# Routed tiles: where TensorE's sequencer reads each tile's expert number

### What does this kernel compute?

```python
out = jnp.zeros_like(xf)
for e in range(E):
    out = out + cw[:, e:e + 1] * _mlp(xf, gate_w[e], up_w[e], down_w[e])
moe = out.reshape(B, S, H)
```

### Which lines change?

In each pair of tiles the three reads at the top become one. The odd tile's own number `here` is still read ahead of everything. The number of the tile before is read inside the odd tile, behind its gate product; the number of the tile after is read behind its up product and returned, so that the even tile gets both of its numbers in registers. The pairs that are written out are changed alike. The number of reads stays three per pair; no matmul, wait or DMA is added or taken away.

```diff
-            def turn_of(n, u, e_before, e, first=False, last=False):
+            def turn_of(n, u, here, before=None, after=None):
                 pe.wait_ge(xT_ready, n + 1)
-                if not first:
+                if before is not None:
                     pe.wait_ge(act_ready, n)
-                up(ps_g[u], 0, e, u).then_inc(g_done, 1)
-                if not first:
+                up(ps_g[u], 0, here, u).then_inc(g_done, 1)
+                e_before = expert_of(n - 1) if before is True else before
+                if before is not None:
                     turn_mid(n - 1, 1 - u)
-                up(ps_u[u], 1, e, u).then_inc(u_done, 1)
-                if not last:
+                up(ps_u[u], 1, here, u).then_inc(u_done, 1)
+                e_after = expert_of(n + 1) if after else None
+                if after is not None:
                     turn_x(n + 1, 1 - u, 8 * (n + 1 - (1 - u)) + 16)
-                if not first:
+                if before is not None:
                     if not isinstance(n, int) or n > 1:
                         pe.wait_ge(y_ready, n - 1)
                     down(n - 1, e_before)
+                return e_after
 
             def two_tiles(i):
-                before, here, after = expert_of(2 * i - 2), expert_of(2 * i - 1), expert_of(2 * i)
-                turn_of(2 * i - 1, 1, before, here)
-                turn_of(2 * i, 0, here, after)
+                here = expert_of(2 * i - 1)
+                after = turn_of(2 * i - 1, 1, here, before=True, after=True)
+                turn_of(2 * i, 0, after, before=here, after=False)
...
-            before, here, after = expert_of(N - 3), expert_of(N - 2), expert_of(N - 1)
-            turn_of(N - 2, 1, before, here)
-            turn_of(N - 1, 0, here, after, last=True)
+            here = expert_of(N - 2)
+            after = turn_of(N - 2, 1, here, before=True, after=True)
+            turn_of(N - 1, 0, after, before=here)
             turn_mid(N - 1, 0)
```

More of the change, by code:

```diff
@@ L1581, in _ @@
             turn_x(0, 0, 16)
-            turn_of(0, 0, None, expert_of(0), first=True)
+            turn_of(0, 0, expert_of(0), after=False)
             two_tiles(1)
```

### What does the profiler show before the change?

How to read it: one execution, slowest core, us unless ns; L and a number is a source line. 1 busy time by engine, 2 the same in 40 slices (tenths; PEclk the granted TensorE clock), 3 DMA queues, 4 the chain that set the end, 5 groups by cost and what they waited for, 6 DMA issues and landing times. The chain is left out here.

```text
span 3466.6 us, 72626 instructions
## 1 busy us (share of the span) xinstructions
PE 2999.4 (87%) x27712; PEld 1666.6 (48%) x27713; DVE 1422.7 (41%) x3112; ACT 961.4 (28%) x2547; POOL 813.3 (23%) x770
## 2 busy tenths in 40 slices
PE   5999999966999999999999999999899978007698
PEld 3666666643443444344444444458655545006454
DVE  4666666653232323223222222344222226996311
ACT  2555555532111111111111111121122226652111
POOL 1100000000222222222222222242344423004243
PEclk9999999977999999999999999999999989558699
DMA  6000000003000000000000000041122244105143
GB/s 217 23 22 22 22 22 22 22 5 122 23 17 23 17 17 22 16 23 17 23 17 23 17 23 16 23 173 45 39 42 42 42 90 124 55 0 178 53 113 72
DMA packets 81230, 163.26 MB, mean 47 GB/s; under 512 B 12056, under 2 KB 54936, under 8 KB 76408
## 3 DMA queue, kind: packets, MB, share of 16 engines
q1 hardware_dynamic: 56472, 106.67, 9.8%
q0 software_dynamic: 21360, 37.53, 5.0%
q10 hardware_dynamic: 3184, 15.86, 1.2%
HBM read 119.63 MB, written 40.37 MB: 46 GB/s over the span
## 5 line engine op out<-in xcount | busy, mean ns | idle before, releaser
L909 PE MATMUL gru_ps_rz<-whh,scratch 128*32 128x512 f32 x6400 | 707.4, 594 | 0.0
L675 POOL TENSOR_TENSOR scratch<-scratch 128x1024 f32<-128x1024 f32 (+3 forms) x246 | 367.6, 1519 | 820.8 <-DVE stat L689 695.9
L909 PEld LDWEIGHTS gru_ps_rz<-whh,scratch 128*32 128x32 f32 x6400 | 197.8, 110 | 452.0 <-issue 452.0
L914 PE MATMUL gru_ps_n<-whh,scratch 128*32 128x256 f32 x6400 | 363.6, 379 | 0.0
L841 DVE TENSOR_TENSOR scratch<-scratch,gru_state 128x256 f32<-128x256 f32 x100 | 47.0, 470 | 661.1 <-ACT scratch L870 661.1
L524 PE MATMUL att_turned<-ident,att_probs 100*121 100x100 f32 x1536 | 273.3, 288 | 31.0 <-ACT att_probs L357 25.1
L914 PEld LDWEIGHTS gru_ps_n<-whh,scratch 128*32 128x32 f32 x6400 | 208.0, 110 | 180.0 <-issue 59.8
L524 PEld LDWEIGHTS att_turned<-ident,att_probs 100*121 100x121 f32 x1536 | 213.5, 186 | 164.4 <-issue 130.6
L428 DVE TENSOR_REDUCE att_neg_max<-att_score 100x1 f32<-100x361 f32 x512 | 248.2, 526 | 57.6 <-PE att_score L516 57.5
L357 ACT ACTIVATE att_probs<-att_score,att_neg_max 100x361 f32<-100x361 f32 x512 | 261.3, 569 | 9.8 <-DVE att_neg_max L428 9.8
L870 ACT ACTIVATE scratch<-gru_ps_rz 128x512 f32<-128x512 f32 x100 | 59.7, 597 | 720.1 <-PE gru_ps_rz L909 720.1
(11 more groups left out here) (369 smaller groups left out, 4359.9 us busy)
## 6 DMA issues: line engine op xcount, KB each, us to landing
table<-in_w SPq DMA_DIRECT2D x16, 1024.0 KB, 6.8
states<-gru_state SPq DMA_DIRECT2D x100, 128.0 KB
scratch<-states SPq DMA_DIRECT2D x25, 512.0 KB, 3.6
whh<-in_whhT POOLq DMA_DIRECT2D x8, 1536.0 KB, 17.3
att_c_in<-in_ctxT SPq DMA_DIRECT2D x32, 363.0 KB, 2.9
dist_ctx<-in_ctxT SPq DMA_DIRECT2D x32, 363.0 KB, 5.6
align_ctx<-in_ctx_rows SPq DMA_DIRECT2D x32, 363.0 KB
whh<-in_guT ACTq DMA_DIRECT2D x8, 1024.0 KB, 11.8
```

What stands on the lines that cost most here:

```text
L675: done = nc.gpsimd.tensor_tensor(last.prod[:, row:row + rows, :], a, b, ALU.mult)
L909: last = nc.tensor.matmul(ps_rz[quarter(q), :], stateT[c % 2][:, quarter(c // 2)], rz_columns(whh, c, q), start=False, stop=(c == GC - 1))
L914: last = nc.tensor.matmul(ps_n[quarter(q), 0:GQ], stateT[c % 2][:, quarter(c // 2)], n_columns(whh, c, q), start=(c == 0), stop=(c == GC - 1))
```

### What were the times without the change?

| | |
|---|---|
| median of 3 runs | 3467.62 us (3458.16 to 3470.05) |
| profiled execution, its own time | 3468.27 us |
| its span, first to last instruction | 3466.6 us |
| PE busy in the span | 2999.4 us (87%) |
| DVE, ACT, POOL busy | 1422.7, 961.4 and 813.3 us |
| first routed tile's gate product | 2465.36 us after the span's start |
| last routed tile's down product begins | 2822.70 us |
| next PE work (stage of distances) | 2844.47 us |

### Did it help?

Faster: a run takes 0.59% less time than it did.

| | before | after |
|---|---|---|
| median of 7 runs | 3463.3 us (3458.16 to 3470.05) | 3446.68 us (3430.37 to 3448.98) |
| profiled execution, its own time | 3468.27 us | 3446.68 us |
| its span | 3466.6 us | 3445.0 us |
| PE busy in the span | 2999.4 us | 2992.4 us |
| from tile 1's gate product to tile 56's | 342.69 us | 320.20 us |

The ratio of the times over all runs is 0.9941, with a 95% interval of 0.9923 to 0.996: 0.4 to 0.8% faster, some 14 to 27 us. The two medians alone give 0.9952, inside that interval. The forecast was 3445 us, 1.7 under the median, and faster by more than 0.3%.

The account below looks back on a forecast made before the run. PE bounds the stage, idling at the loop's top behind three reads. 22.1 us for 26 crossings plus 0.38 at the exit, less 0.2 in the tail, is 22.3 off the 3467.62 median: 3445 us, range 3435 to 3458.

Parts of the forecast that it names:

- The sum: Whole stage: 22.1 us from 26 loop crossings plus 0.38 at the loop's exit, 22.5 us saved.
- the listed idle time: PE's 26 "issue" waits ahead of the gate product in the loop: 15.3 us together, 0.59 each, against a true 0.85.
- the count of tiles by 5.82: Tile 1 to 56: 342.69 us measured against 55 undisturbed tiles of 5.82, 320.1, so an excess of 22.6 us.
- Where the product would be ready: Loop's top: with two of three reads gone, the sequencer has the gate product ready 1.47 us sooner, at 2608.7.
- The deadline: Even-to-odd crossing: PE wants the gate product's first weights 0.21 us ahead of its start, at 2609.23.
- the third rival: Loop's top: the one read left takes as long as two; 0.2 + 0.10 us a crossing stays, 3453 us; chance 0.04.
- the gap of 0.75: Even-to-odd crossing at the loop's top: gate product could start at 2609.44 but starts at 2610.19, 0.75 us lost.
- The cover of the moved reads: Odd tile, behind gate and up products: reads of 0.73 us cost nothing, PE having enough work queued ahead.
- the slower rival: Odd tile: the moved reads stop the array, costing 1.46 us a pair to save 0.85; 3484 us; chance 0.04.
- POOL's scatter: Behind each tile: scatter chain's cycle, between below 5.82 and 6.00 us, becomes the bound; up to 3455 us; chance 0.08.
- The 0.2 us allowed in the tail: Behind the loop: 0.2 us taken off the gain because tile 55's scatter comes sooner after 54's.
- Code fetch: Loop's branch back: moved code must be fetched each turn, 0.5 us for 25 turns, 12.5 us lost, 3458; chance 0.05.

### Why was the prediction right, and where its steps were not?

**The size of the gain: right, to the hundredth.** The sum said 22.5 us in the stage; it is 22.49. Both ways to it held: the listed idle time with the 0.26 a crossing that the list doesn't have (0.16 hidden by overlapping ends, 0.10 of the slow product), and the count of tiles by 5.82. The kernel without reads shows why the second is safe: 5.82 is what PE's matmuls need, reads or none.

**Where the product would be ready: right.** The sequencer was to have it ready at 2608.7 in the old times for a start at 2609.44, 0.74 ahead; after the change it is some 0.7 ahead.

**The deadline: wrong.** The step that failed is "PE wants the first weights when the last row of the down product starts, 0.21 ahead of its own start". That is when weights are loaded if they are there, not when they must be. The kernel with one read moved loads them at 2602.39 for a product at 2602.40 and loses 0.10, not 0.2 and 0.10. From this wrong step came "the second read pays too, by half": it brings 2.0 of 22.5 us, a tenth. In the third rival ("ready at 2609.5", 3453) the same step put 8 us on a case that costs 2: half the change is nearly as good as all of it, because the gap of 0.75 happens to be one read long. The forecast didn't hang on it, since with one read left the product is early by either deadline.

**The cover of the moved reads: right.** Both reads cost nothing, and the slower rival (3484) is out: reads don't stop the array. The prediction saw a lead of 1 us in a tile that had begun late, and 0.5 us more in the new order, 1.5 together. The unused reads measure it: the third makes the turn 0.46 late, so that the lead behind the one read that is needed is three reads, 2.0 to 2.2 us, less 0.46, or 1.6 to 1.7. Past it the loss is what the rival had foretold in kind, an "issue" gap at line 1547.

**Tile 1 gains nothing: right.** It has the same wait of 0.55 us for ACT in both kernels, and what it starts at is set by code ahead of the stage.

**POOL's scatter: right that it isn't the bound, wrong on its size.** "Below 5.82 and 6.00" took the late scatter of the earlier trace rows and the last one's 5.84 for the chain's cycle. With less work on PE the usual cycle is not above 4.96; in the loop only the late one is longer, 5.58. The last two scatters after the change lie 2805.84 - 2800.18 = 5.66 apart with "issue" ahead of the second, so 5.84 was no fixed length either. The late scatter is that of the same tile, number 37, before, after and with half of the down product, whatever its time, and in the kernel without reads too, where every tile takes the same weights; what makes it late isn't known, and it wasn't tried. The 0.2 us allowed in the tail was not lost: from tile 56's gate product to the next stage it is 2821.76 - 2793.63 = 28.13 us, against 2844.47 - 2815.53 = 28.94 before (the earlier trace rows and the table of before). In the kernel with one read moved it is 28.22, in the one with the loop across a block 27.97, in the four with unused reads inside the tile or with none 28.56 to 28.65, and with four reads at the top 29.05. So half a microsecond there may be no more than the spread between executions; the cause isn't settled.

**Code fetch: right that it plays no part**, in the kernel after (one packet from 2485 to 2785, as before) and in the one made to cross a block.

**The median: nearer than it deserved.** The sum's 3446.0 for the profiled execution against 3446.68 is the fairer comparison, but there is luck in it too: ahead of the stage these two executions differ by 0.59 us only, while tile 1 starts anywhere between 2461.05 and 2475.02 in the ten kernels' traces. Between medians the gain is 16.6 us, not 22.3, mainly because the seven runs of before have their median at 3463.3 and not at 3467.62. The stage repeats to 0.01 us in four kernels; the rest doesn't. Tile 1's gate product, behind code that no kernel here changes, starts at 2473.43 after the change, and in the kernel with the loop across a block at

```profile
2466.67 1.98 PE L1540 MATMUL mix_ps_g<-whh,mix_room 128*128 x4 [0.55 <-ACT mix_room L1187]
```

6.8 us sooner, more than the whole of its lower time (3440.8 against 3446.68, 5.9). For the same reason 3439.13 of the kernel with one read moved doesn't make it the better one: its stage is 2.0 us longer.

The prediction set the clock aside, and for this stage rightly: it is granted 1.00 before and after. But the whole times after the change go with the granted clock's mean over the program. The four longest of the seven, 3446.68 to 3448.98 us, have a mean of 0.936 to 0.938; the three shortest, 3430.37 to 3442.03, have 0.940 or 0.941. Other runs are less orderly (of the kernel before, 3457.21 and 3466.84 us both at 0.939), and no experiment was made on it, so that the clock is the cause of the spread is not shown.

### What carries over to other kernels?

Register reads on PE's sequencer were free here as long as they stood behind enough work already handed out, so read each number as late as its first use allows and as far behind a long product as can be, not all at a loop's top where the queue has just run low. Size such a change by counting: distance per tile where nothing is late, times the tiles, against the distance measured from first to last; and compare that stage, which repeats to 0.01 us, rather than whole times, which spread over 12 us before and 19 us after in seven runs each. To learn whether a gain ends in the next bound, shorten the engine's work in an experiment and see which wait appears.

### What did the runs show of the hardware?

- A weights load that starts only with its matmul (2602.39 for 2602.40) costs that matmul 0.10 us and nothing more, where 0.2 us of delay had been expected besides.
- One read of an integer from SBUF into a register of PE's sequencer is a load of 0.30 us, but 0.72 to 0.76 us of a crossing with its arithmetic and bounds test (34.1 - 15.3 us of waits, or 19.82 us of stage, over 26 crossings).
- Behind the gate product of 1.72 us PE's queue hid three such reads (stage 320.52 against 320.20, all of it in the first pair), and not the fourth (334.73).
